# Attention with a query shift that is turned once, and two new orders of its engines' work

### What does this kernel compute?

```python
def _L0_gnn_ref(x, spatial_encoding, edge_encoding, Wq, Wk, Wv, Wo):   # both encodings are adj
    n, d = x.shape
    h = Wq.shape[0] // d
    scale = d ** (-0.5)
    q = (x @ Wq.T).reshape(d, n, h)
    k = (x @ Wk.T).reshape(d, n, h)
    v = (x @ Wv.T).reshape(d, n, h)
    a = jnp.einsum('dnh,dmh->dnm', q, k) * scale
    a = a + spatial_encoding + edge_encoding
    a = jax.nn.softmax(a, axis=2)
    out = jnp.einsum('dnm,dmh->dnh', a, v)
    out = out.reshape(n, h * d)
    return out @ Wo.T
...
x = _layernorm(x + _L0_gnn_ref(x, adj, adj, L0_gnn_Wq, L0_gnn_Wk, L0_gnn_Wv, L0_gnn_Wo), axis=-1)
```

### Which lines change?

The shift is turned into one block of 32 partitions and copied by ScalarE once; GpSimd copies it on to the second block (K). The kinds of the tiles and all eight lists are new: plan a goes from 10 tiles of kind A, 3 of D and 13 of B to 8, 6 and 12; plan b from 2, 10 and 14 to 2, 12 and 12. The pairs of tiles in one instruction change with the lists. The loads stay.

```diff
--- before.py
+++ after.py
@@ -347,7 +347,7 @@
 UNITS = 4
 PIECE = HALF // UNITS
 PRODUCTS = 4 * C
-SHIFTS = ((32, 64), (64, 96))
+SHIFT, SHIFT_TWIN = slice(32, 64), slice(64, 96)
 PRODUCT_ROWS = (0, 96)
 PAIRS = RT // 2
 LAGS = 3
@@ -397,35 +397,36 @@
 
 FULL = Plan(
     "a", first_row=0, rows=ROWS * (RT - 2), pieces=4, ring=18,
-    kinds="AABBABBBAADABBDDABBBABBABA",
+    kinds="BDABADBAABDABBBABBBDDABDAB",
     pe="""
-    U0:0 U1:0 Q0:2 Q1:2 A0:2 A1:2 P10:3 P11:3 Q2:2 U2:0 Q3:2 Q4:2 U3:0 A4:2 P12:3 Q5:2 Q6:2 U4:0 Q7:2 U5:0
-    Q8:2 A8:2 U6:0 Q9:2 Q10:2 A9:2 Q11:2 U7:0 A11:2 Q12:2 U8:0 P0:2 Q13:2 Q14:2 Q15:2 U9:0 P1:2 P2:2 Q16:2
-    Q17:2 U10:0 A16:2 P3:2 P4:2 U11:0 Q18:2 Q19:2 Q20:2 U12:0 A20:2 P5:2 S0:1 P6:2 U13:0 Q21:2 Q22:2 U14:0
-    P7:2 P8:2 Q23:2 U15:0 Q24:2 Q25:2 A23:2 A25:2 P9:2""",
+    U0:0 Q0:2 Q1:2 Q2:2 U1:0 P10:3 A2:2 P11:3 U2:0 Q3:2 Q4:2 Q5:2 A4:2 P12:3 U3:0 Q6:2 Q7:2 U4:0 A7:2 S0:1
+    Q8:2 U5:0 A8:2 Q9:2 U6:0 P0:2 Q10:2 Q11:2 Q12:2 U7:0 A11:2 P1:2 U8:0 Q13:2 Q14:2 Q15:2 U9:0 A15:2 P2:2
+    U10:0 Q16:2 Q17:2 U11:0 Q18:2 P3:2 Q19:2 U12:0 Q20:2 Q21:2 P4:2 P5:2 A21:2 U13:0 Q22:2 U14:0 P6:2 P7:2
+    Q23:2 U15:0 Q24:2 Q25:2 A24:2 P8:2 P9:2""",
     dve="""
-    G0:1 M0:0 M1:0 M2:0 M3:0 M4:0 M5:0 M6:0 D10:2 M7:0 M8:0 D14:2 D15:2 M9:0 M10:0 M11:0 M12:0 M13:0 M14:0
-    M15:0""",
+    G0:1 M0:0 D1:2 M1:0 M2:0 D5:2 M3:0 M4:0 M5:0 M6:0 D10:2 M7:0 M8:0 M9:0 M10:0 M11:0 D19:2 M12:0 D20:2
+    M13:0 M14:0 D23:2 M15:0""",
     act="""
-    E25:3 X21:3 X22:3 E0-1:2 X24:3 C2:2 C3:2 E4:2 O0:3 C5:2 C6-7:2 X2:2 E8:2 X3:2 E9:2 X5:2 E11:2 C12:2
-    X10:2 C13:2 X6-7:2 X14:2 X15:2 C17:2 E16:2 X12-13:2 C18:2 C19:2 E20:2 X17:2 T0:1 C21:2 C22:2 X18-19:2
-    C24:2 E23:2""",
+    X22-23:3 C0:2 X25:3 E2:2 X1:2 C3:2 E4:2 O0:3 X0:2 C6:2 E7:2 X3:2 T0:1 E8:2 C9:2 X5-6:2 C12:2 E11:2 X10:2
+    X9:2 C13:2 C14:2 E15:2 C16:2 C17:2 C18:2 X12-13:2 X14:2 X19:2 X16:2 E21:2 C22:2 X20:2 X17:2 X18:2 C25:2
+    E24:2""",
     pool="""
-    B24:3 V0:1 B2:2 B3:2 B5:2 B6-7:2 B12:2 B13:2 B17:2 B18:2 B19:2 B21:2 B22:2""")
+    B25:3 V0:1 B0:2 B3:2 B6:2 K0:1 B9:2 B12:2 B13:2 B14:2 B16:2 B17:2 B18:2 B22:2""")
 REST = Plan(
     "b", first_row=ROWS * (RT - 2), rows=N - ROWS * (RT - 2), pieces=2, ring=18,
-    kinds="DDBBDBBDBBBADBDBBDBBBDBDAD",
+    kinds="BDBBBDBBDBBDBDBBDDBDADDDDA",
     pe="""
-    Q0:2 Q1:2 U0:0 Q2:2 P10:3 P11:3 Q3:2 Q4:2 Q5:2 P12:3 Q6:2 Q7:2 Q8:2 U1:0 U2:0 Q9:2 Q10:2 Q11:2 A11:2
-    P0:2 Q12:2 Q13:2 Q14:2 U3:0 U4:0 Q15:2 Q16:2 P1:2 P2:2 P3:2 Q17:2 U5:0 Q18:2 Q19:2 P4:2 P5:2 Q20:2 Q21:2
-    U6:0 Q22:2 P6:2 Q23:2 U7:0 Q24:2 A24:2 S0:1 P7:2 Q25:2 P8:2 P9:2""",
+    Q0:2 Q1:2 U0:0 Q2:2 Q3:2 Q4:2 Q5:2 U1:0 Q6:2 Q7:2 Q8:2 U2:0 Q9:2 Q10:2 Q11:2 Q12:2 Q13:2 U3:0 Q14:2
+    Q15:2 Q16:2 P0:2 Q17:2 U4:0 Q18:2 P1:2 S0:1 Q19:2 U5:0 Q20:2 A20:2 P2:2 Q21:2 Q22:2 U6:0 P3:2 P4:2 P5:2
+    Q23:2 Q24:2 U7:0 Q25:2 A25:2 P6:2 P7:2 P8:2 P9:2 P10:2 P11:2 P12:2""",
     dve="""
-    G0:1 D0:2 D1:2 M0:0 D4:2 D7:2 M1:0 M2:0 D12:2 D14:2 M3:0 M4:0 D17:2 M5:0 D21:2 M6:0 D23:2 M7:0 D25:2""",
+    D1:2 M0:0 D5:2 M1:0 D8:2 M2:0 D11:2 D13:2 M3:0 D16:2 D17:2 M4:0 D19:2 M5:0 D21-22:2 M6:0 D23:2 D24:2
+    M7:0 G0:0""",
     act="""
-    X22-23:3 X25:3 C2:2 X0-1:2 C3:2 C5:2 O0:3 X4:2 C6:2 C8:2 X2-3:2 C9-10:2 E11:2 X5-6:2 C13:2 X7-8:2 X12:2
-    C15-16:2 X9-10:2 X13-14:2 C18:2 C19:2 X17:2 C20:2 X15-16:2 C22:2 X18:2 X19:2 E24:2 T0:1 X20-21:2""",
+    C0:2 C2:2 C3:2 C4:2 C6:2 C7:2 X0-1:2 C9:2 C10:2 X8:2 X2-3:2 C12:2 X4-5:2 C14:2 C15:2 X6-7:2 X16:2 C18:2
+    X17:2 T0:1 X9-10:2 E20:2 X11-12:2 X13-14:2 X15:2 X21-22:2 X18-19:2 E25:2 X23:2 X24:2 O0:2""",
     pool="""
-    V0:1 B2:2 B3:2 B5:2 B6:2 B8:2 B9-10:2 B13:2 B15-16:2 B18:2 B19:2 B20:2 B22:2""")
+    V0:1 B0:2 B2:2 B3:2 B4:2 B6:2 B7:2 B9:2 B10:2 B12:2 B14:2 B15:2 B18:2 K0:1""")
 
 
 def turn_adjacency(nc, sem, plan, adj, adj_split, adj_turned):
@@ -681,6 +682,7 @@
         scored, unit_done, max_ready = sem(f"{tag}_scored"), sem(f"{tag}_unit_done"), sem(f"{tag}_max_ready")
         shift_split, shift_turned, shift_taken = sem(f"{tag}_shift_split"), sem(f"{tag}_shift_turned"), sem(f"{tag}_shift_taken")
 
+        shift_doubled = sem(f"{tag}_shift_doubled")
         turned = {"A": sem(f"{tag}_added_pe"), "D": sem(f"{tag}_turned_dve"), "B": sem(f"{tag}_turned_act")}
         freed = {"A": sem(f"{tag}_raised_psum"), "D": sem(f"{tag}_added_dve"), "B": sem(f"{tag}_copied_act")}
         added_pool, raised = sem(f"{tag}_added_pool"), sem(f"{tag}_raised")
@@ -932,6 +934,34 @@
                 pool.tensor_tensor(parts[:, :, 2], left[0:ROWS, :], parts[:, :, 1], ALU.subtract) \
                     .then_inc(shift_split, 1)
 
+            def double_shift(item, p, t, at):
+
+                done = issued_before(t, at)
+                for counted in done:
+                    pool.wait_ge(*counted)
+                    pool.sem_inc(passed_pool, 1)
+                pool.wait_ge(shift_taken, item + 1)
+                pool.sem_inc(passed_pool, 1)
+                pool.tensor_copy(q_op[p][SHIFT_TWIN, :], q_op[p][SHIFT, :]).then_inc(shift_doubled, 1)
+                pool.wait_ge(shift_doubled, item + 1)
+                pool.sem_inc(passed_pool, 1)
+
+            def issued_before(t, at):
+
+                found = {}
+                for back in range(LAGS + 2):
+                    for kind, i, lag in reversed(plan.pool[:at] if back == 0 else plan.pool):
+                        name = "add" if kind == "B" else "split"
+                        if kind == "K" or name in found or not reached(t, back, lag):
+                            continue
+                        item = t - (back + lag)
+                        found[name] = added_until(item, i) if kind == "B" else (shift_split, item * SPLITS + SPLITS)
+                return list(found.values())
+
+            def reached(t, back, lag):
+
+                return not isinstance(t, int) or 0 <= t - back - lag < STEPS
+
             def add_beside(item, w):
 
                 tiles = moved_as[w]
@@ -940,12 +970,19 @@
                 pool.tensor_tensor(ring_of(tiles), ring_of(tiles), adj_of(tiles), ALU.add).then_inc(added_pool, 1)
 
             def body(t, p, chunk, local):
-                for kind, i, item, deep, lag in planned(plan.pool, t, p):
+                at = -1
+                for kind, i, lag in plan.pool:
+                    at += 1
+                    if isinstance(t, int) and not 0 <= t - lag < STEPS:
+                        continue
+                    item, deep = t - lag, (p - lag) % 2
                     if kind == "B":
                         for w in moved_as[i] if opens_chunk(local, lag) else []:
                             pool.wait_ge(adj_t_loaded[w], chunk * 16 + 16)
                             pool.sem_inc(passed_pool, 1)
                         add_beside(item, i)
+                    elif kind == "K":
+                        double_shift(item, deep, t, at)
                     else:
                         split(item, deep)
 
@@ -974,12 +1011,14 @@
             def slot_free(n, t):
 
                 kind, w = SLOTS[n - TURNS]
-                t = t - 1 if n < TURNS else t
-                item = t - (1 if kind == "S" else 2)
+                before = t - 1 if n < TURNS else t
+                item = before - (1 if kind == "S" else 2)
                 if isinstance(t, int) and not 0 <= item < STEPS:
+                    if item >= STEPS:
+                        slot_free(n - TURNS, t)
                     return
                 if kind == "S":
-                    pe.wait_ge(shift_taken, item * 2 + 2)
+                    pe.wait_ge(shift_taken, item + 1)
                 else:
                     pe.wait_ge(*freed_until(item, w))
 
@@ -1029,9 +1068,8 @@
                 n = SLOTS.index(("S", 0))
                 slot_free(n, t)
                 for j in range(PIECES):
-                    for a, b in SHIFTS:
-                        mm = pe.matmul(turn[a:b, n % TURNS, j * ROWS:j * ROWS + ROWS], shift[0:ROWS, p, j, :],
-                                       ident_b[0:ROWS, 0:ROWS], start=True, stop=True)
+                    mm = pe.matmul(turn[SHIFT, n % TURNS, j * ROWS:j * ROWS + ROWS], shift[0:ROWS, p, j, :],
+                                   ident_b[0:ROWS, 0:ROWS], start=True, stop=True)
                 mm.then_inc(shift_turned, 1)
 
             def body(t, p, chunk, local):
@@ -1041,7 +1079,7 @@
                     elif kind == "Q":
                         if i == 0:
                             pe.wait_ge(qk_loaded[deep], uses(item, deep, QK_LOADS))
-                            pe.wait_ge(shift_taken, item * 2 + 2)
+                            pe.wait_ge(shift_doubled, item + 1)
                         slot_free(SLOTS.index(("Q", i)), t)
                         products(item, deep, i)
                     elif kind == "A":
@@ -1139,9 +1177,8 @@
             def take_shift(item, p):
 
                 act.wait_ge(shift_turned, item + 1)
-                for a, b in SHIFTS:
```

(4 more changed lines are left out.)

### What did one profiled run look like?

One profiled execution on the slowest core, in us unless ns is written; L12 is line 12 of the kernel. 1 busy time (PEld: TensorE's weight loads), 2 busy tenths in 40 slices (PEclk: granted clock), 3 DMA queues, 4 the chain that ended last, 5 costly groups with the idle time before them and its releaser, 6 DMA issues. The chain is left out here.

```text
span 22535.4 us, 707661 instructions
## 1 busy us (share of the span) xinstructions
PE 19611.4 (87%) x195280; PEld 9429.7 (42%) x195280; DVE 16696.7 (74%) x32974; ACT 18875.7 (84%) x34148; POOL 14542.6 (65%) x14546
## 2 busy tenths in 40 slices
PE   4499999999999999999999999999997777766844
PEld 1344443444434444344444444344443444446714
DVE  1488887888878888788888888788885666674182
ACT  1499999999999999999999999999996777553342
POOL 1288887888878888788877888788885555400000
PEclk6799999999999999999999999999998777788967
DMA  6611112111121111211122111211111111312433
GB/s 174 217 61 61 61 61 83 61 61 62 61 82 62 61 61 61 83 61 61 61 77 67 61 61 62 83 61 62 61 61 58 64 64 64 102 67 100 149 130 112
DMA packets 902473, 1761.41 MB, mean 78 GB/s; under 512 B 182713, under 2 KB 642176, under 8 KB 868960
## 3 DMA queue, kind: packets, MB, share of 16 engines
q1 hardware_dynamic: 898487, 1714.23, 23.9%
q0 software_dynamic: 3744, 44.28, 0.6%
HBM read 1545.38 MB, written 212.41 MB: 78 GB/s over the span
## 5 line engine op out<-in xcount | busy, mean ns | idle before, releaser
L940 POOL TENSOR_TENSOR a_probs_t<-a_probs_t,a_adj_f 128x512 f32<-128x512 f32 (+2 forms) x9216 | 12435.1, 1376 | 2740.9 <-ACT a_probs_t L1129 2695.3
L1077 DVE CUSTOM_DVE_ANT_1 a_unused<-a_score,a_adj 128x832 bf16<-128x832 f32 x12288 | 12024.5, 1020 | 2629.0 <-PE a_score L970 2608.4
L1137 ACT ACTIVATE a_probs_t<-a_probs_t 128x512 f32<-128x512 f32 (+2 forms) x9984 | 7542.9, 798 | 0.4 <-POOL a_probs_t L940 0.3
L992 PE MATMUL a_turn<-a_q,a_k 64*128 64x512 f32 (+1 forms) x19968 | 6338.2, 463 | 252.9 <-DMA a_q<-q_planes 82.9
L970 PE MATMUL a_score<-a_k_max,a_q_max 64*128 64x416 f32 x24576 | 5796.8, 399 | 251.6 <-DMA a_q_max<-q_planes 146.1
L1129 ACT ACTIVATE a_probs_t<-a_turn 128x512 f32<-128x512 f32 (+2 forms) x9216 | 5855.4, 690 | 42.0 <-PE a_turn L992 22.4
L1021 PE MATMUL a_acc<-a_probs_t,a_v 128*9 128x256 f32 x79872 | 5631.9, 381 | 2.5 <-ACT a_probs_t L1137 1.6
L1122 ACT ACTIVATE a_probs_t<-a_turn 128x512 f32<-128x512 f32 (+1 forms) x6912 | 4759.8, 703 | 229.7 <-PE a_turn L1003 202.5
L992 PEld LDWEIGHTS a_turn<-a_q,a_k 64*128 64x128 f32 (+1 forms) x19968 | 2807.5, 184 | 3450.1 <-issue 1092.3
L970 PEld LDWEIGHTS a_score<-a_k_max,a_q_max 64*128 64x128 f32 x24576 | 2472.1, 185 | 1692.5 <-issue 847.7
L1003 PE MATMUL a_turn<-a_adj_t,a_thrice_b 128*32 128x512 bf16 x30720 | 2796.9, 389 | 42.2 <-DMA a_adj_t<-a_adj_split 42.2
(11 more groups left out here) (277 smaller groups left out, 12316.8 us busy)
## 6 DMA issues: line engine op xcount, KB each, us to landing
a_k_max<-k_planes SPq DMA_DIRECT2D x1536, 208.0 KB
a_k<-k_planes SPq DMA_DIRECT2D x1536, 208.0 KB
a_v<-v_tiles SPq DMA_DIRECT2D x768, 117.0 KB
hop_rows_in<-in_adj_dram SPq DMA_DIRECT2D x50, 1663.5 KB
b_k_max<-k_planes SPq DMA_DIRECT2D x256, 208.0 KB
b_k<-k_planes SPq DMA_DIRECT2D x256, 208.0 KB
a_q_max<-q_planes SPq DMA_DIRECT2D x1536, 32.0 KB
a_q_max<-q_planes SPq DMA_DIRECT2D x3072, 16.0 KB
```

The costliest lines, as they stand in the source:

```text
L940: pool.tensor_tensor(ring_of(tiles), ring_of(tiles), adj_of(tiles), ALU.add).then_inc(added_pool, 1)
L992: mm = pe.matmul(turn[0:n, SLOTS.index(("Q", w)) % TURNS, 0:CROWS], k_op[p][rows, i * 128:i * 128 + n], q_op[p][rows, :], start=True, stop ...
L1077: dve.tensor_tensor_reduce(out=unused[0:ROWS, k % 2], in0=score[k % 2][0:ROWS, :, 0:PIECE], in1=adj_rows[0:ROWS, j].rearrange("q (s n) -> ...
L1137: act.activation(ring_of(tiles), ring_of(tiles), ACT.Exp, scale=2.0).then_inc(raised, 1)
```

### How long did it take before?

| | before |
|---|---|
| median of three runs | 22528.26 us (22520.38 to 22534.46) |
| the profiled execution | 22537.06 us, span 22535.4 us |
| TensorE busy | 19611.4 us, 87% |
| ScalarE busy | 18875.7 us, 84% |
| VectorE busy | 16696.7 us, 74% |
| GpSimd busy | 14542.6 us, 65% |
| mean granted TensorE clock | 0.922 |

### What was predicted before the run?

ScalarE was taken to bound plan a: 0.8 us a step less work, about a third given back, leaves 0.6 us, over 768 steps 460 us less, so 22070 us, with 21840 to 22340 holding it 8 times in 10.

### Faster or slower?

Change in run time: -2.6%.

| | before | after |
|---|---|---|
| median | 22526.51 us (4 runs) | 21938.99 us (21931.76 to 21948.53, 4 runs) |
| the profiled execution | 22537.06 us, span 22535.4 us | 21948.53 us, span 21946.8 us |
| ScalarE busy | 18875.7 us | 18266.7 us |
| VectorE busy | 16696.7 us | 18205.8 us |
| GpSimd busy | 14542.6 us | 14126.9 us |

The time is 0.9738 of before, with an interval of 0.9727 to 0.9749: 588 us less. It lies inside the range that was given.

What follows compares the result with a forecast made beforehand.

Steps and rivals of the forecast that it cites:

- ScalarE bounds plan a: Plan a, 768 of 896 steps: ScalarE, busy 1992.88 of 2000 us, sets the pace at 20.7 us a step.
- ScalarE's work falls from 20.7 to about 19.9 us: Plan a step: one tile pass less (0.4 to 0.5 us) and one shift copy less (0.4) bring ScalarE to 19.9 us.
- one pass over a tile less: ScalarE in plan a: 39 tile passes become 38, worth 0.4 to 0.5 us a step.
- priced the copy at 0.4 us: ScalarE in plan a: one of two shift copies goes, worth by estimate 0.4 us a step.
- A third of the gain is given back: Plan a: VectorE at 19.3 us frees the same three PSUM slots; about a third of 0.8 us lost, step 20.15 us.
- GpSimd stays near 17 us: Plan a step: GpSimd, at 16.9 us, loses one tile and gets a copy, so it stays near 17 us.
- Plan b stays: Plan b: query loads stay, awaited 4 us in nearly every step, so its steps should stay too.
- The way to the slower side: Plan a: late VectorE tiles stall TensorE, ScalarE idles 1.4 us; steps 21.3 us, 22950 us; slower by over 0.2%: 0.11.

### Why was the prediction right in time and wrong in its sizes?

The main cause of the 588 us is that ScalarE, which sets the pace of plan a, copies the turned shift once in a step instead of twice, and that in the new lists GpSimd makes the second copy at a place where no engine waits for it. With the second copy put back on ScalarE in the new lists, the kernel took 22437.9 us, 499 us more than the changed kernel; the other 88 us came from the new kinds, pairs and lists. With the new copy path in the old lists it took 22503.8 us, 23 us less than before; with GpSimd's copy left out of that, so that half of the score tiles went without their shift, 22083.8 us, 458 us less. So the copy is worth 460 to 500 us, and with the shift's path at either of the two places tried in the old lists nearly all of it is lost again.

Point by point:

- *ScalarE bounds plan a.* Right: after the change it is busy for 1995 of 2000 us, and a copy given back to it cost 0.65 us in each of the 768 steps. It needs a condition that the prediction did not state, that GpSimd's additions come in time. In the old lists with GpSimd's copy, ScalarE was relieved by 0.49 us a step and idled 0.47.
- *ScalarE's work falls from 20.7 to about 19.9 us.* Right in the sum (19.95), but by luck: its two terms were both mis-sized, one too large and one too small. The prediction priced one pass over a tile less at 0.4 to 0.5 us; the new kinds and lists with both copies on ScalarE gained only 0.11 us of its work a step, and 88 us in all. They have two pairs of tiles fewer, and a pair had held the engine for 0.90 us where two single passes take 1.04, so the pairs take back 0.28 us, about half of the pass; where the rest went was not followed. The Trainium skill's page Perfetto Trace Analysis, section Optimizing Scalar/DVE Operations, says that ScalarE pays an overhead with each instruction and that grouping helps where the engine is saturated. The traces agree, with 0.14 us for a pair. The prediction priced the copy at 0.4 us; it measured 0.61 us from start to start, and 0.65 in the step, because a copy of the shift does not overlap with its neighbours as tiles do.
- *A third of the gain is given back, because VectorE stands close behind ScalarE and both free the same slots.* Wrong: nothing of it was. The step shrank by 0.74 us with 0.71 us of ScalarE's work gone, where the forecast had it shrink by 0.58 (rounded to 0.6), and this is why it asked for 460 us and not for 588. VectorE stands at 19.33 us, as forecast (19.3), and has 0.66 us of a step left. When VectorE was given the second copy, which took it 1.50 us, the step grew by 1.07 us and the kernel took 22743.7 us; it was not shown whether VectorE was full then or only late, as ScalarE waited 0.58 us a step for the addition behind the copy.
- *GpSimd stays near 17 us, and no wait is priced for its copy.* The count was right (16.57 us), and in the new lists ScalarE has no wait for it. But that a copy fits into an engine which is busy for five sixths of a step was not looked into, and in the old lists it failed. GpSimd was not full there: of 20.70 us it was busy for 17.55 and idled 1.79 for ScalarE's tiles. What counted in these traces was the place. GpSimd's copy, 1.36 us with its idle time, stood ahead of two additions, and ScalarE waited 0.47 us a step for the second. With the shift turned and copied earlier in the step, GpSimd idled between its copy and the addition that ScalarE waited for, so that its copy was not the hold-up; ScalarE waited 0.27 us there because its own copy no longer stood ahead of that raise, TensorE waited 0.30 us for the slot of the shift, and the kernel took 22484.9 us. That the new lists need their one tile less on GpSimd is not shown.
- *Plan b stays.* Right: its steps took 17.4 us before and after, and still wait for the query loads.
- *The way to the slower side,* VectorE late among the maxima, did not come about. The lists can fail in that manner, though: with one raise of ScalarE moved to the end of the old list, TensorE waited 1.5 us a step for it, and the kernel took 23651.3 us.

What share each of the new kinds, pairs and places has was not taken apart further, nor were 20 us outside plan a's steps. The old lists with GpSimd's copy behind its last additions, and ScalarE's where it was, were not tried.

### What carries over to other kernels?

An engine that is busy for 99% of a stretch sets the pace only while its inputs come in time, so before work is moved to a less busy engine, see in its timeline which instructions will stand behind the new one, and who waits for them: GpSimd idled 1.8 us of a step, and still its copy of 0.6 us made ScalarE wait 0.47. Price an instruction by the distance between starts in the timeline, not by its length and not by that of a neighbour of another shape. Moves that gain little one by one (88 and 23 us) can gain much together (588), when one frees the bound engine and the other gives the moved work a place where nobody waits for it.

### What did the runs show of the hardware?

- A VectorE copy of 32 x 512 fp32 from SBUF to SBUF took 1.50 us in the median beside GpSimd additions of 1.28 us: one that began behind an addition ended 0.28 us behind its end, and one that began 0.03 us ahead of it took 0.42 us, and the addition 1.52. The same copy took 0.59 us on ScalarE (out of PSUM) and 0.61 us on GpSimd.
- ScalarE's passes over 128 x 512 start 0.48 to 0.52 us apart, but its copies of 32 x 512 start 0.61 us apart.
- A GpSimd instruction that waits for GpSimd's own result of an instruction before it starts 0.34 to 0.42 us later around the copy, and about 0.18 us later within the split of the shift.
